# Two-layer ViT tower: split products that open on the tokens' high part

## The edit

The five products of a split multiplication are put in another order, so that the three that read only the high part of the tokens come first. A new helper, `high_then_low`, awaits the high part ahead of a stage's first matmul and the low part ahead of the fourth matmul of its first group. All six kinds of stages use it (hid0 had no such wait of its own before). Two stages get other PSUM regions: the third turn goes from region 1 to 0, and the first two parts of hid1 swap regions 0 and 1, so that no stage opens in the region that VectorE still reads for the low part.

```diff
-TURN_BANK = {1: 0, 2: 3, 3: 1, 4: 0}
-HIDDEN_BANK = [[1, 2, 0], [0, 1, 2]]
+TURN_BANK = {1: 0, 2: 3, 3: 0, 4: 0}
+HIDDEN_BANK = [[1, 2, 0], [1, 0, 2]]
...
-                return [(x(0, 0), w(0)), (x(0, 0), w(1)), (x(1, 0), w(0)), (x(0, 1), w(2)), (x(1, 1), w(2))]
+                return [(x(0, 0), w(0)), (x(0, 0), w(1)), (x(0, 1), w(2)), (x(1, 0), w(0)), (x(1, 1), w(2))]
...
+            def weighted_pairs(w, x):
+                return [(b, a) for a, b in products(lambda part, k: x[:, part, k, :], w)]
+
+            def high_then_low(p, count, groups):
+
+                pe.wait_ge(xn_high[p], count)
+                for g, (dst, pairs) in enumerate(groups):
+                    for j, (a, b) in enumerate(pairs):
+                        if g == 0 and j == 3:
+                            pe.wait_ge(xnT_ready[p], count)
+                        last = t_.matmul(dst, a, b, start=(j == 0), stop=(j == len(pairs) - 1))
+                return last
...
-            def hidden(p, n, j, chunk):
-                for c in (2 * j, 2 * j + 1):
-                    last = weighted(bank[p][HIDDEN_BANK[n][j]][:, (c % 2) * SP_:(c % 2 + 1) * SP_], chunk(c),
-                                    (xnT, tokT)[n][p])
-                last.then_inc(hid_done[p], 1)
+            def hidden(p, it, n, j, chunk):
+                high_then_low(p, norm_count(4, it) if n else norm_count(2, it),
+                              [(bank[p][HIDDEN_BANK[n][j]][:, (c % 2) * SP_:(c % 2 + 1) * SP_],
+                                weighted_pairs(chunk(c), (xnT, tokT)[n][p])) for c in (2 * j, 2 * j + 1)]
+                              ).then_inc(hid_done[p], 1)
...
                 elif name == "q0":
-                    pe.wait_ge(xnT_ready[p], norm_count(1, it))
                     if not isinstance(it, int) or it:
                         pe.wait_ge(v_ready[p], 2 * it)
-                    for m in range(2):
-                        last = weighted(b[3][:, m * SP_:(m + 1) * SP_], columns(qk_fold, slice(m * 128, (m + 1) * 128)),
-                                        tokT[p])
-                    last.then_inc(g_done[p], 1)
+                    high_then_low(p, norm_count(1, it),
+                                  [(b[3][:, m * SP_:(m + 1) * SP_],
+                                    weighted_pairs(columns(qk_fold, slice(m * 128, (m + 1) * 128)), tokT[p]))
+                                   for m in range(2)]).then_inc(g_done[p], 1)
...
                 elif name[:4] == "hid1":
-                    pe.wait_ge(xnT_ready[p], norm_count(4, it))
```

More of the change, by code:

```diff
@@ L666, in products @@
             def products(x, w):
-                return [(x(0, 0), w(0)), (x(0, 0), w(1)), (x(1, 0), w(0)), (x(0, 1), w(2)), (x(1, 1), w(2))]
+                return [(x(0, 0), w(0)), (x(0, 0), w(1)), (x(0, 1), w(2)), (x(1, 0), w(0)), (x(1, 1), w(2))]
             def weighted(dst, w, x):
-                return accumulate(dst, [(b, a) for a, b in products(lambda part, k: x[:, part, k, :], w)])
+                return accumulate(dst, weighted_pairs(w, x))
+            def weighted_pairs(w, x):
[8 more added lines that the diff above has]
+                return last
             def tokens(p, t=None, xT=xnT):
@@ L690, in turn_tokens, with values @@
                 last.then_inc(xn_turned[p], 1)
[L692 to L695, removed]
-            def hidden(p, n, j, chunk):
-                for c in (2 * j, 2 * j + 1):
-                    last = weighted(bank[p][HIDDEN_BANK[n][j]][:, (c % 2) * SP_:(c % 2 + 1) * SP_], chunk(c),
-                                    (xnT, tokT)[n][p])
-                last.then_inc(hid_done[p], 1)
+            def values(p, n, it, b, w, xT):
+                high_then_low(p, norm_count(n, it), [(b[0:R, t * D:(t + 1) * D], products(tokens(p, t, xT), columns(w)))
+                                                     for t in range(T)]).then_inc(v_done[p], 1)
+            def hidden(p, it, n, j, chunk):
[3 more added lines that the diff above has]
+                              ).then_inc(hid_done[p], 1)
             def hid_out(p, it, n, t, w, pair):
@@ L741, in stages @@
                 elif name == "q0":
-                    pe.wait_ge(xnT_ready[p], norm_count(1, it))
                     if not isinstance(it, int) or it:
                         pe.wait_ge(v_ready[p], 2 * it)
-                    for m in range(2):
-                        last = weighted(b[3][:, m * SP_:(m + 1) * SP_], columns(qk_fold, slice(m * 128, (m + 1) * 128)),
-                                        tokT[p])
-                    last.then_inc(g_done[p], 1)
+                    high_then_low(p, norm_count(1, it),
+                                  [(b[3][:, m * SP_:(m + 1) * SP_],
+                                    weighted_pairs(columns(qk_fold, slice(m * 128, (m + 1) * 128)), tokT[p]))
+                                   for m in range(2)]).then_inc(g_done[p], 1)
                 elif name == "v0":
-                    pe.wait_ge(xnT_ready[p], norm_count(1, it))
                     if not isinstance(it, int) or it:
                         pe.wait_ge(low_ready[p], 2 * it - 1)
-                    values(p, it, b[1], attn_wv, tokT)
+                    values(p, 1, it, b[1], attn_wv, tokT)
                 elif name == "s0":
@@ L784, in stages @@
                         pe.wait_ge(w1_loaded[p], 48 * it + 48)
-                    hidden(p, 0, int(name[5]), lambda c: columns(w1_sb[p], slice(c * 128, (c + 1) * 128)))
+                    hidden(p, it, 0, int(name[5]), lambda c: columns(w1_sb[p], slice(c * 128, (c + 1) * 128)))
                 elif name[:4] == "out0":
@@ L794, in stages @@
                 elif name in ("qk1_0", "qk1_1"):
-                    pe.wait_ge(xnT_ready[p], norm_count(3, it))
                     j = int(name[4])
[L797 to L800, removed]
+                    high_then_low(p, norm_count(3, it),
+                                  [(b[1 + j][0:KC, (e % 2) * SP_:(e % 2 + 1) * SP_],
+                                    weighted_pairs(columns(qk_wT, slice(e * KC, (e + 1) * KC)), xnT[p]))
+                                   for e in (2 * j, 2 * j + 1)]).then_inc(qk_done[p], 1)
                 elif name == "v1":
-                    pe.wait_ge(xnT_ready[p], norm_count(3, it))
-                    values(p, it, b[3], v_wT, xnT)
+                    values(p, 3, it, b[3], v_wT, xnT)
                 elif name[0] == "max":
@@ L859, in stages @@
                 elif name[:4] == "hid1":
-                    pe.wait_ge(xnT_ready[p], norm_count(4, it))
                     if name == "hid1_2" and not (isinstance(it, int) and it >= PAIRS - 2):
                         pe.wait_ge(tok_ready[p], it + 3)
-                    hidden(p, 1, int(name[5]), lambda c: columns(fc1_wT, slice(c * 128, (c + 1) * 128)))
+                    hidden(p, it, 1, int(name[5]), lambda c: columns(fc1_wT, slice(c * 128, (c + 1) * 128)))
                 elif name[:4] == "out1":
```

## The computation

```
h = tokens(x) + pos                                     # 64 x 197 x 192
h = h + attn0(layernorm(h))                             # one head: softmax(q k^T / sqrt(192)) v
h = h + ffn0(layernorm(h))                              # one expert of three per image, 192 -> 768 -> 192, gelu
h = h + attn1(layernorm(h))                             # 12 heads of 16, qkv, softmax, projection
h = h + ffn1(h), layernormed tokens in                  # patches: 192 -> 768 -> 192; 6 leading tokens: routed atoms
```

## The kernel as it stood

| what | value |
|---|---|
| time, median of 3 runs | 3085.68 us (3084.01 to 3088.59) |
| the profiled execution: its own time, its span | 3087.1 us, 3085.3 us |
| TensorE matmuls (PE) busy | 2781.4 us, 90% |
| TensorE weight loads (PEld) busy | 2576.9 us, 84% |
| VectorE (DVE), ScalarE (ACT) busy | 2025.1 us (66%), 1407.5 us (46%) |
| chain that ended last, by engine | PE 70%, DVE 21%, issue 4%, ACT 3% |
| mean granted TensorE clock | 0.949 |

### Its profile

One profiled execution on the slowest core, in us unless ns is written; L12 is line 12 of the kernel. 1 busy time (PEld: TensorE's weight loads), 2 busy tenths in 40 slices (PEclk: granted clock), 3 DMA queues, 4 the chain that ended last, 5 costly groups with the idle time before them and its releaser, 6 DMA issues.

```text
span 3085.3 us, 63497 instructions
## 1 busy us (share of the span) xinstructions
PE 2781.4 (90%) x23190; PEld 2576.9 (84%) x23190; DVE 2025.1 (66%) x5096; ACT 1407.5 (46%) x2902; POOL 358.4 (12%) x746
## 2 busy tenths in 40 slices
PE   6699999999999999999999999999999999998868
PEld 4588988898888888888988888889888988888756
DVE  4466676667666766676677667766766676677434
ACT  2245444454454445445544454454444444544421
POOL 0111011111111111111111111111111111110000
PEclk9799999999999999999999999999999999999868
DMA  4322222122222212222222222222222222222130
GB/s 119 105 66 79 90 88 66 63 90 88 67 78 90 78 58 81 90 65 81 86 88 67 66 86 88 67 78 90 88 63 66 90 87 67 78 75 67 59 82 19
DMA packets 101374, 238.85 MB, mean 77 GB/s; under 512 B 24950, under 2 KB 78471, under 8 KB 90316
## 3 DMA queue, kind: packets, MB, share of 16 engines
q1 hardware_dynamic: 101324, 238.18, 25.2%
HBM read 164.70 MB, written 13.82 MB: 58 GB/s over the span
## 4 chain that ended last, share of the span: by engine, by line
PE 70%; DVE 21%; issue 4%; ACT 3%; POOL 1%; SPq 1%; DMA 1%; DVEq 0%; ACTq 0%; POOLq 0%
PE banks L663 42%; PE banks L708 16%; DVE inv L1100 7%; PE banks L818 4%; DVE hx L996 4%; DVE sums L1098 2%; DVE stats L982 2%; PE banks L688 2%; PE banks L836 2%; ACT xT L1228 1%; PE banks L849 1%; DVE hx L1073 1%; PE banks L763 1%; DVE headT L1102 1%; DVE xnT L1021 1%
## 5 line engine op out<-in xcount | busy, mean ns | idle before, releaser
L1089 DVE TENSOR_REDUCE nmax<-banks 99x4 f32<-99x788 f32 x384 | 360.1, 973 | 79.4 <-PE banks L818 78.0
L607 POOL TENSOR_TENSOR var_eps<-moments,eps 99x2 f32<-99x2 f32 x256 | 50.3, 196 | 2561.0 <-DVE moments L987 2561.0
L1272 ACT ACTIVATE probs_rest<-banks 99x396 f32<-99x396 f32 x512 | 231.7, 499 | 240.9 <-PE banks L836 233.5
L849 PE MATMUL banks<-probs_rest,vals 99*32 99x198 f32 (+1 forms) x2048 | 182.5, 373 | 120.8 <-DVE headT L1102 117.9
L663 PE MATMUL banks<-tok_wT,xT 128*99 128x192 f32 x1536 | 274.6, 330 | 10.4 <-ACT xT L1228 10.4
L836 PE MATMUL banks<-q_stack,shared 128*99 128x198 f32 x1536 | 253.5, 280 | 27.3 <-ACT probs_first L1272 27.1
L1100 DVE RECIPROCAL inv<-sums 128x198 f32<-128x198 f32 x192 | 267.2, 1392 | 6.6
L708 PE MATMUL banks<-fc_wT,hidT 128*99 128x192 f32 x1536 | 270.4, 326 | 0.0
L708 PE MATMUL banks<-w_sb,hidT 128*99 128x192 f32 x1536 | 268.1, 326 | 0.0
L663 PEld LDWEIGHTS banks<-tok_wT,xT 128*99 128x99 f32 x1536 | 243.5, 167 | 16.0 <-DVE xT L1006 15.4
L836 PEld LDWEIGHTS banks<-q_stack,shared 128*99 128x99 f32 x1536 | 184.9, 172 | 78.9 <-ACT probs_first L1272 38.8
(11 more groups left out here) (189 smaller groups left out, 5240.8 us busy)
## 6 DMA issues: line engine op xcount, KB each, us to landing
shared<-w_split SPq DMA_DIRECT2D x64, 1152.0 KB
xin<-in_x_dram SPq DMA_DIRECT2D x32, 1176.0 KB
w_sb<-in_L_ffn_W_dram SPq DMA_DIRECT2D x64, 576.0 KB, 5.7
q_stack<-hi SPq DMA_DIRECT2D x128, 148.5 KB, 2.5
shared<-hi SPq DMA_DIRECT2D x128, 148.5 KB, 2.5
q_stack<-low SPq DMA_DIRECT2D x64, 148.5 KB, 2.3
shared<-low SPq DMA_DIRECT2D x64, 148.5 KB, 2.5
out_dram<-hx SPq DMA_DIRECT2D x64, 73.5 KB
```

Source lines behind the costliest of these rows:

```text
L849: last = t_.matmul(b[2][r:r + 32, 0:SP_], vals[p][0:rows, kt, head(h), :], ring(p, h)[0:rows, kt, :], start=(kt == 0), stop=(kt == T - 1))
L1089: v.tensor_reduce(nmax1[p][:, :, 2 * j:2 * j + 2].rearrange("p t h -> p h t"), src, AX, ALU.max, negate=True).then_inc(nmax1_ready[p], 1)
L1272: s_.activation(ring(p, s).rearrange("p k s -> p (k s)"), b[s % 2][0:R, 0:T * SP_], ACT.Exp).then_inc(p1_ready[p], 1)
```

## Timing with the edit

Change in run time: +0.94%.

| | before | with the change |
|---|---|---|
| median of 4 runs | 3087.14 us (3084.01 to 3088.82) | 3116.47 us (3112.57 to 3118.07) |
| the profiled execution: its own time, its span | 3087.1, 3085.3 us | 3117.7, 3115.9 us |
| mean granted TensorE clock | 0.949 | 0.930 |

The ratio is 1.0094, 95% interval 1.0077 to 1.0112: 29 us slower, where 9 us faster was forecast.

A forecast was written before the change was run, and what follows sets the result against it. The prediction took TensorE, busy 90% of the span, as the bound; four fifths of the 11.4 us of waits for the low part gave 9 us, so 3085.7 - 9 = 3077 us, range 3069 to 3086.

The forecast's parts named there:

- The wait that goes: TensorE before a split product, mainly q0: waits for VectorE's low part, 11.4 us in 34 waits, go almost wholly.
- The met waits inside groups are free: Split stages: 704 waits inside a group and some 200 more at openings seem free when already met.
- The strongest way to slower: Fourth matmul of split stages: the wait holds up its weight load, 0.028 us lost 704 times, giving 3097 us.
- Slower: Whole kernel: slower by over 0.2%, chance 0.11.
- The size: Whole kernel: four fifths of 11.4 us kept, 9 us faster, 3077 us.
- carrying the gain to the end: Behind q0: ScalarE copies, tok matmuls and a VectorE chain follow TensorE, so four fifths of 11.4 us is kept.

## Afterwards

### Why the prediction was wrong

Moving the three matmuls of q0 that read only the high part ahead of the wait for the low part is enough for it: with that alone the kernel took 3114.15 us. Five passes in seven got shorter, from about 88.75 us to 88.3 to 88.6 us, but two in seven take 93.1 us, with a stretch of 13.65 us at half clock where before no steady stretch was over 6.9 us. Over the 29 whole passes of the steady part the long ones add 35 us and the others give back 7 us. With seven throwaway matmuls ahead of each of two waits in a buffer's pass, so that the clock stays at 1.00 in the steady passes, the same change makes the kernel faster, 3029.35 against 3039.84 us. That the clock is the cause and not a bystander is shown by this, and by the two kernels whose pass was made shorter or longer by three matmuls at q0 of the other buffer, where TensorE had no such wait: 0.34 us less work a pass on the old kernel took 3117 us (median, at a clock of 0.931), 0.34 us more on the changed one 3088 us (0.951).

**The wait that goes: right.** The prediction held that TensorE's wait for the low part, 11.4 us in 34 times, goes almost wholly. It did; 2.0 us of waits for the high part are left. It put this wait on q0 of the wrong buffer (0 for 1), which changed nothing in the sum.

**The met waits inside groups are free: right.** The rest of the change without the early q0 took 3089.63 us, 1.0007 of before, with all its added waits; the interval leaves them 5 us at most. The strongest way to slower that was named, a weight load held up 704 times for 20 us in all, did not happen. Slower had a chance of 0.11, with this as its strongest ground; it came another way.

**The size: near at a steady clock, in part by luck.** 9 us were forecast, four fifths of one wait; with the clock held up the two kernels differ by 10.5 us. But two waits shrank there: the one for the low part from 9.1 us to the 2.0 us for the high part, and one that the prediction did not count, of the token embedding's matmuls for ScalarE's xT, from 10.5 to 2.2 us. Of 15.4 us of waits 10.5 us, about two thirds, reached the end. The runs do not show what each of the two gave.

**The step that failed: carrying the gain to the end.** The prediction kept four fifths of 11.4 us, on the grounds that the work behind q0 follows TensorE. That took TensorE's speed for given, and put a change of its clock at nothing without a reason. The table of the kernel before had a mean clock of 0.949; the prediction did not use it. In the steady part the clock falls during or just behind waits of about 1 us for VectorE's headT, and how long it stays down differs with where in the work it falls. In one pass of the changed kernel it fell ahead of the heads' matmuls and came back 13.65 us later; in the next it fell 0.6 us after they began and came back after 6.9 us. A shift of 0.3 us a pass is enough to bring long falls about in two passes of seven, and the kernel took 29 us more where 9 us less was forecast. The range, 3069 to 3086 us, had no room for it.

**What the half clock costs.** The 93.07 us pass has 17.2 us at half clock, its neighbour of 88.26 us has 6.9 us: 10.3 us more go with 4.8 us, 0.47 us for each. The Trainium skill (TensorE: Matmul & The Clock Gate, section "HAM oscillation — how this bites in real kernels") puts the loss at half of the throttled time; the trace agrees for this pair of passes. It does not for the more frequent long pass: that one has about 24 us at half clock and takes 93.18 us, hardly more than the one with 17.2 us. Over the whole span that rule would give an estimate of half of 121 us, 61 us, where the runs give 40 us (29 us of loss and the 10.5 us of gain that it hid), so the measurement decides: a part of the time at half clock costs nothing here. The same section of the Trainium skill traces such falls to waits for DMA, of about 3 to 5 us, that recur in every tile. In this trace too the falls come with recurring waits, but these are for VectorE and last about 1 us each; none on headT is longer than 2.4 us.

**What stays open.** The runs show that the pattern follows the timing of the passes; they do not show by what rule a given wait brings a fall, or why the old pass length of 88.75 us has the milder pattern. The old kernel with three matmuls fewer shows that it is not fixed by the program either: of its ten runs two took 3079.4 and 3085.7 us, at clocks of 0.942 and 0.938.

### What to carry to other kernels

Where the granted clock is below 1 in the steady part, read the profile by passes, with their lengths and clocks, before you price a change of some tenths of a microsecond: the answer of the clock can be several times the gain, and of either sign. Test such a change with the clock held up: here seven throwaway matmuls ahead of each of two waits of about 1 us in a buffer's pass showed both the change's own worth (10.5 us) and a larger gain that had nothing to do with it (48 us). A shorter time at half clock is not by itself a gain: count passes and their lengths, as passes with 17 and with 24 us at half clock took the same 93.1 us here. And to tell a clock effect from a cost of the new code, move the same amount of time at an unrelated place.

### What the runs showed of the hardware

About the falls of the clock TensorE stood idle only in short pieces: 0.41 us, and then 0.96 us in which the fall at 1513.3 lies, and no wait on headT in the whole trace is longer than 2.4 us. In the steady part the stretches at half clock last 3.5 to 13.65 us. The lengths of the passes repeat in a fixed pattern: with the change, those of 93 us come in turn every third and every fourth pass. Taking three matmuls out of each pass of the kernel before cost 29 us (by the median of ten runs), and putting three into the changed one gave 28 us back.
